# Two ScalarE tasks of a fused two-layer kernel placed later in its order

### Which function is being tuned?

```python
x = hidden                                   # 32 sequences x 512 tokens x 256
xn = layernorm(x)
s = local_attn(rms(global_attn(rms(xn))))    # 16 heads of 16, residuals inside
g = silu(quantized(xn @ H) @ ternary_weight.T)
x = x + s * g                                # x1 below
xn = layernorm(x)                            # the second normalization, xn2 below
s = linear_recurrence(xn)                    # complex diagonal state, scan over time
g = silu(moe(xn))                            # 8 experts, top 1, capacity 2560 slots
return x + s * g
```

### What was edited?

ScalarE's root of the second normalization goes from step 16 to step 18, and its copy of the first half of the transposed x (`xT`) from step 17 to step 18. Both then stand behind the exponentials of step 18. The other engines' orders are as they were.

```diff
 WHEN = {
...
-    "stats": 3, "normed": 9, "rstd": 5, "r1": 11, "xT0": 17, "xT1": 16, "p0_0": 20, "p0_1": 23, "p0_2": 26, "p0_3": 28,
+    "stats": 3, "normed": 9, "rstd": 5, "r1": 11, "xT0": 18, "xT1": 16, "p0_0": 20, "p0_1": 23, "p0_2": 26, "p0_3": 28,
...
-    "rstd2": 16, "xn2": 19, "zT0": 22, "zT1": 21, "skip": 24, "logit": 24, "logit_exp": 24, "count": 25, "scatter": 27, "u0_0": 24,
+    "rstd2": 18, "xn2": 19, "zT0": 22, "zT1": 21, "skip": 24, "logit": 24, "logit_exp": 24, "count": 25, "scatter": 27, "u0_0": 24,
```

### What did one profiled run look like?

How to read it: one execution, slowest core, us unless ns; L and a number is a source line. 1 busy time by engine, 2 the same in 40 slices (tenths; PEclk the granted TensorE clock), 3 DMA queues, 4 the chain that set the end, 5 groups by cost and what they waited for, 6 DMA issues and landing times. The chain is left out here.

```text
span 4974.6 us, 82268 instructions
## 1 busy us (share of the span) xinstructions
PE 4247.7 (85%) x25352; PEld 2455.7 (49%) x25352; DVE 3064.8 (62%) x5652; ACT 2320.2 (47%) x5098; POOL 2277.2 (46%) x2578
## 2 busy tenths in 40 slices
PE   5888888888888888888888888888777999999997
PEld 3444444444444444444444444444444666666665
DVE  6577676766667676767666676767654443443333
ACT  4655454545555554545455455545421333333333
POOL 2445444544444444544444444444543545545554
PEclk8899888998989898989898898889888999999999
DMA  9100000000000000000000000100003445444442
GB/s 311 52 26 27 23 22 23 22 24 31 22 23 28 25 23 24 26 23 22 23 31 23 23 23 23 31 23 24 21 22 112 138 124 143 120 121 117 125 131 72
DMA packets 238021, 279.53 MB, mean 56 GB/s; under 512 B 33549, under 2 KB 216911, under 8 KB 237520
## 3 DMA queue, kind: packets, MB, share of 16 engines
q1 hardware_dynamic: 202192, 197.48, 13.1%
q0 software_dynamic: 35328, 75.89, 5.8%
HBM read 167.43 MB, written 126.75 MB: 59 GB/s over the span
## 5 line engine op out<-in xcount | busy, mean ns | idle before, releaser
L1233 ACT ACTIVATE probs_all<-score 128x384 f32<-128x384 f32 (+2 forms) x2560 | 1112.4, 503 | 1087.4 <-PE score L943 1085.2
L771 POOL TENSOR_SCALAR_AFFINE_SELECT probs_all<-probs_all 128x512 f32<-128x512 f32 x1024 | 731.2, 714 | 1879.5 <-ACT probs_all L1233 1820.5
L970 PE MATMUL work<-probs_all,v_sb 128*32 128x192 f32 (+4 forms) x8192 | 685.6, 404 | 111.2 <-issue 93.5
L943 PE MATMUL score<-qT,kT 64*128 64x384 f16 (+2 forms) x2560 | 572.1, 363 | 222.6 <-ACT probs_all L1233 215.4
L943 PEld LDWEIGHTS score<-qT,kT 64*128 64x128 f16 x2560 | 160.2, 94 | 731.2 <-ACT probs_all L1233 369.8
L895 PE MATMUL work<-wo,attnT 128*128 128x256 f32 x1024 | 301.8, 447 | 106.5 <-DVE attnT L1533 106.5
L778 POOL TENSOR_SCALAR_AFFINE_SELECT probs_all<-probs_all 128x512 f32<-128x512 f32 (+1 forms) x512 | 344.3, 672 | 66.2
L970 PEld LDWEIGHTS work<-probs_all,v_sb 128*32 128x32 f32 x8192 | 169.0, 112 | 338.2 <-issue 273.3
L1055 PE MATMUL work<-zT,bT 128*128 128x512 f32 x512 | 278.8, 683 | 53.4 <-DVE xT L1573 52.9
L895 PEld LDWEIGHTS work<-wo,attnT 128*128 128x128 f32 x1024 | 216.0, 222 | 165.4 <-issue 121.5
L1146 PE MATMUL work<-qx,probs_all 128*128 128x256 f32 x1280 | 281.4, 380 | 4.9 <-DVE probs_all L1863 2.9
(11 more groups left out here) (262 smaller groups left out, 8271.0 us busy)
## 6 DMA issues: line engine op xcount, KB each, us to landing
slots<-zeros SPq DMA_DIRECT2D x72, 520.0 KB, 9.1
x_in<-in_x SPq DMA_DIRECT2D x32, 512.0 KB, 4.3
x<-in_x SPq DMA_DIRECT2D x32, 512.0 KB, 3.8
kept_x<-x SPq DMA_DIRECT2D x32, 512.0 KB, 2.9
kept_s<-s_out SPq DMA_DIRECT2D x32, 512.0 KB, 3.1
xn<-slots SPq DMA_DIRECT2D x20, 520.0 KB, 4.0
qk<-slots SPq DMA_DIRECT2D x20, 520.0 KB, 4.0
qT<-in_W SPq DMA_DIRECT2D x8, 1024.0 KB
```

The source lines that it names most:

```text
L771: tri = pool.affine_select(out=pr[:, :, 0:P], in_=pr[:, :, 0:P], compare_op=ALU.is_ge, fill=0.0, base=0, pattern=[[0, GH], [1, P]], channe ...
L943: mm(score[c % 3][:, 0:heads * w].rearrange("p (h w) -> p h w", h=heads), kT[kind][rows_, kb, g // 2, :], qT[kind][rows_, at:at + heads, k ...
L970: last = mm(bank(name)[32 * j:32 * j + 32, kb * P:kb * P + w], v_sb[2 if kind else b][:, kb, 2 * (g // 2) + j % 2, :], pr[:, j, :], start= ...
L1233: f(pr[:, h0:h0 + 2 * heads - 1:2, :], score[chunk % 3][:, 0:heads * w].rearrange("p (h w) -> p h w", h=heads), ACT.Exp, scale=HD ** -0.5) ...
```

### What were the times without the change?

| what | value |
|---|---|
| time, median of 3 runs | 4973.46 us (4972.61 to 4982.04) |
| the profiled execution: its time, its span | 4976.68 us, 4974.6 us |
| TensorE matmul busy | 4247.7 us (85%) |
| VectorE busy | 3064.8 us (62%) |
| ScalarE busy | 2320.2 us (47%) |
| GpSimd busy | 2277.2 us (46%) |
| mean granted TensorE clock | 0.912 |

### Faster or slower?

Change in run time: -0.36%.

The changed kernel takes 4958.03 us, median of 6 runs (4952.79 to 4960.72), against 4973.09 us for the kernel before beside it. The ratio is 0.9964, 95% interval 0.9952 to 0.9976. The profiled execution took 4959.36 us with a span of 4957.2 us, 17.4 us shorter than before's; the granted clock of TensorE is 0.908 on the mean, after 0.912.

The account below looks back on a forecast made before the run. TensorE was taken to pace the 32 turns, standing still for ScalarE around step 18. Transposes 1.4 us earlier in 31 turns give 43 us, 42 expected after later waits: 4931 us, range 4908 to 4963.

Parts of the forecast that it names:

- forecast of 42 us: Whole kernel: expected gain of 42 us, from 43 us over 31 turns less what later waits may take back; faster 0.83.
- The sum of the forecast: Fused loop: transposes of the second normalized x 1.4 us earlier, times 31 turns, 43 us; 42 expected after later waits.
- ScalarE's wait for the variance takes in the four exponentials of step 18: ScalarE, before the second normalization's root: exponentials take 1.8 of the 3.35 us wait; root and copy stay in place.
- The projection of x starts 2.2 us earlier, the transposes of the second normalized x 1.4 us: TensorE: projection near 2071.7 instead of 2073.94; transposes about 2075.2 instead of 2076.66, held by VectorE's normalization ending at 2075.09.
- ScalarE comes out 1.77 us lighter, and its later copies follow by about as much: ScalarE after the copy of x: 1.77 us fewer exponentials left, so later copies should come earlier by about as much.
- 1.4 us x 31 turns is 43 us: Fused loop: the transposes' 1.4 us gain counted in 31 turns; later waits may take back some, leaving 42 us.
- The way to the slower side, a root held up behind all four exponentials: Late fourth score or early variance: normalization and transposes slip up to 1.8 us a turn, 5029 us; slower 0.07.

### Why the forecast of 42 us came to 15

**The main cause.** The root and the copy were moved together, and the copy's move took back half or more of what the root's had given, through TensorE's clock. With the root alone moved the kernel took 4937.13 us, 42.6 us under the kernel before. With the copy moved as well it took 4958.03 us, 15.1 us under it. With both moved, and TensorE given three throwaway matmuls in its wait for that copy and two in its next wait, it took 4936.28 us, though nothing was released earlier. So some 22 us hang on TensorE's clock, and not on data that the late copy holds back. By the clock records of the loop TensorE stood at half clock for 775 us with both moved, 737 before, 693 with the root alone, 584 with both moved and the waits filled.

**42.6 us with the root alone, 42 forecast: in part luck.** The sum of the forecast did not come true there. Steps 16 to 31 became 1.00 us shorter a turn, not 1.4, and the rest of the turn, which the forecast held fixed, 0.56 us shorter.

**ScalarE's wait for the variance takes in the four exponentials of step 18: right.** The wait fell from 83.8 to 45.7 us over 25 turns, 3.35 to 1.83 us each, and the root and the copy kept their places in the turn.

**The projection of x starts 2.2 us earlier, the transposes of the second normalized x 1.4 us: right, the second a little low.** Measured 2.20 and 1.76 us in the turn that the forecast used. VectorE's normalization ends the wait ahead of the transposes, as was said. Its end was not fixed, though: the normalization took 1.69 us for 2.01, and this makes the 0.3 us that the forecast was short.

**ScalarE comes out 1.77 us lighter, and its later copies follow by about as much: right in kind, and it is what counts.** Its copy of the transposes came 1.30 us earlier. In the kernel before, with matmuls filling TensorE's 4.25 us wait, the projection ran at full clock and the transposes started 1.5 us earlier, but the kernel took 4976.66 us against 4976.35 for the kernel before: TensorE then waited 1.26 us for ScalarE's copy. The early exponentials are needed, not only a faster projection.

**"1.4 us x 31 turns is 43 us": here it failed.** The product takes each turn as if the rest of it stayed as it was, and it puts no price on the copy's going late. The transposes did start 1.75 us earlier on the mean of 26 turns, yet steps 16 to 31 became only 1.15 us shorter. The transposes came at half clock (1.97 us for 1.09) in 16 of these turns, which is 0.20 us more on the mean (1.63 for 1.43). The half clock ran on for 0.52 us a turn behind them, where the kernel before had none, and TensorE then waited 0.1 us for ScalarE's copy. With the waits filled, 0.41 of these 0.60 us came back. The rest of the turn became 0.49 us longer: the first projection of the next stage, far from the change, took 2.74 us on the mean for 2.11. That leaves 115.00 - 114.34 = 0.66 us a turn. The clock is the term that the sum did not have: its row showed the projection of x at half clock, 2.93 us, and it did not ask where the half clock would lie next.

**The way to the slower side, a root held up behind all four exponentials: did not come.** ScalarE still waited 1.83 us for the variance in each turn.

Behind the 4.25 us wait of the kernel before, the projection took 2.93 us, at half clock, in all 26 turns looked at; with the wait filled it took 1.56. The Trainium skill, "TensorE: Matmul & The Clock Gate", section "HAM oscillation — how this bites in real kernels", says that a wait between bursts of matmuls lets the clock fall and that the next burst then starts at the lower one. The trace agrees for this wait: in the turn shown the clock fell at 2070.28 us, within the wait from 2067.80 to 2072.05.

**Open.** Why the half clock came to lie on the next stage's projection in nearly every turn of the changed kernel, and less often with the root alone, was not tried. The late copy lengthens TensorE's wait from 1.52 to 2.56 us, and filling the waits brings the time back; a path from that wait to the projection a turn later is not shown. With the waits filled the rest of the turn got back 0.57 of the 1.05 us by which it was longer than with the root alone; what keeps the other 0.48 is not shown. Nor was the copy moved alone.

### What carries over to other kernels?

When a change takes a wait away, ask of each piece moved whether it ends a wait of TensorE: the root could go late, since VectorE's variance was later still, but the copy could have been done early, and its going late made steps 16 to 31 only 0.15 us shorter (30.37 us for 30.52) and the rest of the turn 1.05 us longer. Price a change per turn with the granted clock of the stretches beside it, the untouched ones too: here steps 16 to 31 gained 1.15 us a turn, and one projection that was not touched lost 0.63. A few throwaway matmuls in a wait, measured first and sized below it, tell a loss by the clock from a loss by the order.

### What did the runs show of the hardware?

A shorter wait did not keep the projection behind it at full clock: with the root alone moved TensorE stood still 1.52 us ahead of it, and the projection took 2.93 us in the turn shown, 2.88 on the mean, as behind 4.25 us in the kernel before. Behind the longer wait of the changed kernel, 2.56 us, it ran at full clock in 9 of 26 turns, so the length of this one wait does not decide it. At that place the half clock cost nothing, since the transposes wait for VectorE anyway (0.77 us in the turn shown).

An f32 matmul of 384 columns stands in the trace as two, and takes 0.67 us at full clock (22 records in 7.36 us). With 11 of them put into a wait of 4.25 us, or 7 into 2.56 us and 4 into 1.60, the kernels became 0.6 to 2.9% slower than the kernel before.

More clock is not more speed: with throwaway matmuls in four of TensorE's waits, more than fitted, the mean granted clock was 0.948, the highest of all runs, and the time 5030.48 us.
